# Edge lookups of a fused graph-attention and expert kernel: one in each gap of layers 2 and 3, in place of two in each gap of layer 2

## The edit

A gap of layer 2 now takes one lookup instead of two, and the three gaps of layer 3 take one each. Steps 1 to 6 have 6 x 3 x 2 = 36 lookups in both. In the two turns that fill the pipeline (f is None) nothing changes.

```diff
                 def between():
-                    for _ in range(2):
-                        next(small, None)
+                    next(small, None)

                 for s in range(EX):
...
                     if f is not None and (s >= 1 or not f.begins(1)):
                         layer2(*before(f, s, 1), between if 1 <= s <= 6 else nothing)
...
                     if f is not None and (s >= 2 or not f.begins(1)):
-                        layer3(*before(f, s, 2), nothing)
+                        layer3(*before(f, s, 2), between if 1 <= s <= 6 else nothing)
                     if s == (6 if f is not None else 1):
                         for _ in small:
                             pass
```

## The program it belongs to

```python
# graph attention, n = 6250 nodes, H = 4 heads of 64
ft = (feat @ W).reshape(n, H, OUT)
e_src = jnp.sum(ft * w_att_src, axis=-1, keepdims=True)
e_dst = jnp.sum(ft * w_att_dst, axis=-1, keepdims=True)
e = e_src[src] + e_dst[dst]                  # the term e_dst[dst] is the lookup
e = jnp.where(e >= 0, e, NEG_SLOPE * e)
emax = jax.ops.segment_max(e, dst, num_segments=n)
ex = jnp.exp(e - emax[dst])
a = ex / segment_sum(ex, dst)[dst] * dist
out = jax.ops.segment_sum(ft[src] * a, dst, num_segments=n)
# experts, E = 8
w = softmax(x @ Wr + br)
h = relu(_bn(einsum('bfd,edh->bfeh', x, W1) + b1))
h = relu(_bn(einsum('bfeh,ehk->bfek', h, W2) + b2))
y = einsum('bfeh,ehd->bfed', h, Wo) + bo
return einsum('bfed,fe->bfd', y, w)
```

## Where the time went without the edit

| what | before |
|---|---|
| median of three runs | 1687.49 us |
| profiled execution, its own time | 1689.43 us |
| span in the profile | 1687.8 us |
| TensorE matmuls busy | 1503.7 us (89%), 8408 instructions |
| TensorE weight loads busy | 1301.6 us (77%) |
| VectorE busy | 1204.8 us (71%) |
| ScalarE busy | 777.9 us (46%) |
| lookups, matmuls (L639) | 900, 103.5 us busy |
| chain that ended last | PE 67%, DVE 11%, issue 7%, DMA 6% |
| granted TensorE clock, 801 to 914 us | 1.00 |
| granted TensorE clock, slice from 211 to 253 us | 0.5 |

### One profiled run, no edit

One profiled execution on the slowest core, in us unless ns is written; L12 is line 12 of the kernel. 1 busy time (PEld: TensorE's weight loads), 2 busy tenths in 40 slices (PEclk: granted clock), 3 DMA queues, 4 the chain that ended last, 5 costly groups with the idle time before them and its releaser, 6 DMA issues.

```text
span 1687.8 us, 23954 instructions
## 1 busy us (share of the span) xinstructions
PE 1503.7 (89%) x8408; PEld 1301.6 (77%) x8408; DVE 1204.8 (71%) x2151; ACT 777.9 (46%) x1353; POOL 1038.4 (62%) x925
## 2 busy tenths in 40 slices
PE   2663036999999999999999999999999999999998
PEld 1442035888888888888888888888888888888887
DVE  3333166887888788878887888788778877887751
ACT  1331022545545554555455545554555555455543
POOL 1000776777777777777777777777777777777000
PEclk9787556999999999999999999999999999999999
DMA  3332933444343444344434444444444344433000
GB/s 115 105 104 81 305 103 108 128 109 130 110 127 101 128 111 127 101 128 110 124 105 124 114 117 114 116 121 111 118 113 124 106 123 115 124 103 107 19 1 13
DMA packets 105992, 187.46 MB, mean 111 GB/s; under 512 B 38430, under 2 KB 70427, under 8 KB 105842
## 3 DMA queue, kind: packets, MB, share of 16 engines
q0 software_dynamic: 43664, 121.77, 26.2%
q1 hardware_dynamic: 55264, 57.76, 11.7%
q10 hardware_dynamic: 6944, 6.39, 1.2%
HBM read 172.70 MB, written 14.42 MB: 111 GB/s over the span
## 4 chain that ended last, share of the span: by engine, by line
PE 67%; DVE 11%; issue 7%; DMA 6%; POOL 4%; ACT 3%; SPq 0%; DVEq 0%; ACTq 0%; POOLq 0%
PE bankH L691 34%; PE bankY L720 16%; PE bankE L653 5%; PE bankE L654 5%; POOL gath L558 4%; DMA gath<-in_x 4%; ACT msg_hi L855 3%; DVE onehot L1216 2%; PE bankE L589 2%; PE bankE L685 2%; PE bankB L639 1%; DVE x L1322 1%; PE bankA L671 1%; DVE stats L1276 1%; DVE x L1274 1%
## 5 line engine op out<-in xcount | busy, mean ns | idle before, releaser
L558 POOL DMA_INDIRECT gath<-table,src_win x900 | 1031.1, 1146 | 506.6 <-issue 221.3
L883 ACT ACTIVATE h<-bankH,bn_shift,bn_scale 128x250 f32<-128x250 f32 x800 | 402.2, 553 | 442.6 <-PE bankH L691 442.6
L691 PE MATMUL bankH<-h,w 128*128 128x250 f32 x1600 | 446.8, 398 | 0.0
L720 PE MATMUL bankY<-wo,h 128*125 128x256 f32 x1600 | 378.0, 379 | 1.1 <-DVE x L1322 1.1
L691 PE MATMUL bankH<-xT,w 128*128 128x250 f32 x1600 | 376.9, 378 | 0.0
L1258 DVE TENSOR_TENSOR msg_lo<-gath,msg_hi 128x2340 fp32r<-128x2340 f32 x100 | 259.5, 2595 | 131.4 <-ACT msg_hi L855 131.4
L720 PEld LDWEIGHTS bankY<-wo,h 128*125 128x125 f32 x1600 | 298.0, 188 | 43.2 <-issue 1.4
L855 ACT ACTIVATE msg_hi<-gath 128x2340 fp32r<-128x2340 f32 x100 | 215.4, 2154 | 231.3 <-PE bankE L654 228.3
L691 PEld LDWEIGHTS bankH<-xT,w 128*128 128x128 f32 x1600 | 295.4, 191 | 30.7
L691 PEld LDWEIGHTS bankH<-h,w 128*128 128x128 f32 x1600 | 276.7, 199 | 22.3 <-issue 8.5
L1322 DVE SCALAR_TENSOR_TENSOR x<-bankY,gate,x 125x256 f32<-125x256 f32 x400 | 173.9, 475 | 145.5 <-PE bankY L720 145.5
(11 more groups left out here) (155 smaller groups left out, 883.2 us busy)
## 6 DMA issues: line engine op xcount, KB each, us to landing
onehot_t<-dst_low SPq DMA_DIRECT2D x50, 576.0 KB, 4.0
gath<-table,src_win POOLq DMA_INDIRECT x900, 2.8
x_res<-in_x SPq DMA_DIRECT2D x27, 250.0 KB
table<-gath SPq DMA_DIRECT2D x25, 253.9 KB
out<-x SPq DMA_DIRECT2D x25, 250.0 KB
gath<-in_x SPq DMA_DIRECT2D x23, 250.0 KB
w<-in_L_ffn_W ACTq DMA_DIRECT2D x2, 2048.0 KB, 21.7
wo<-in_L_ffn_Wo ACTq DMA_DIRECT2D x1, 2048.0 KB, 37.9
```

The costliest lines, as they stand in the source:

```text
L558: pool.indirect_dma_start(gath[:, g.slot(u), t, :], None, table, bass.IndirectOffsetOnAxis(src_win[:, g.win, u, t:t + 1], 0)).then_inc(row ...
L691: mm = pe.matmul(target[:, hc * 2 * NT:(hc + 1) * 2 * NT], weights[:, e * KC + c, hc * P:(hc + 1) * P], operand(c), start=(c == 0), stop=( ...
L720: mm = pe.matmul(bankY[0:NT, u * D:(u + 1) * D], h2[:, e % 2, c, u, :], wo[:, e * KC + c, :], start=(c == 0), stop=(c == KC - 1))
L883: ins = act.activation(target[:, e % 2, hc, :, :].rearrange("p u n -> p (u n)"), source[:, hc * 2 * NT:(hc + 1) * 2 * NT], ACT.Relu, bias= ...
```

## Measured

The kernel now needs 0.89% more time.

| what | before | after |
|---|---|---|
| median | 1688.82 us (8 runs) | 1703.34 us (7 runs) |
| range | 1685.51 to 1690.61 us | 1700.92 to 1706.64 us |
| span in the profile | 1687.8 us | 1704.2 us |
| one turn of the loop | 56.65 us | 57.25 us |
| chain that ended last | PE 67%, DVE 11%, issue 7% | PE 84%, issue 2%, DVE 2% |

After the change the kernel takes 1.0089 times as long as before, with a 95% interval of 1.0076 to 1.0102: some 14.5 us more. VectorE's and ScalarE's work is the same. (ScalarE takes the results of layers 1 and 2 out of PSUM, L883; those of layer 3 go to VectorE, L1322.) The turns, measured from one start of the router's matmuls (L671) to the next, are 0.60 us longer, and 23 turns of that are 13.9 us: nearly the whole difference.

What follows compares the result with a forecast made beforehand. TensorE was taken to bound the loop. 36 gaps at 0.13 us make 4.7 us a turn instead of 3.1, 1.6 more; over 23 turns 36 us, less a little for VectorE waits: about 1722 us, between 1688 and 1742.

Steps and rivals of the forecast that it cites:

- TensorE bounds the loop: Loop where the change acts: TensorE waited only 3.3 us in 800 us, all for VectorE, never over 0.5 us at once.
- nearly whole: Loop: whatever a turn gains or loses in TensorE's stream passes almost entirely to the kernel's end time.
- a gap pays for the interruption more than for the lookup: Gaps between layer matmuls: of a pair's 0.17 us, up to 0.14 us is the interruption, the second lookup about 0.03 us.
- layer 3 pays alike: Gaps of layer 3, at 1.73 us for four matmuls, should cost the same as those of layer 2.
- The price of a gap with one lookup: Gaps of layers 2 and 3: between 0.10 and 0.14 us, taken as 0.13 us; 36 gaps make 4.7 us a turn.
- the second lookup's price: Second lookup of a pair in a gap: 0.03 us, from two records that start 0.03 us apart.
- if it scales: Row of 18 lookups at half clock: about 0.06 us each, so 0.03 us at full clock if cost follows the clock.
- The lower bound: Gap with one lookup: at least 0.10 us, some 12 us in all; router's f32 matmuls put one load at 0.096 us.
- The wait for VectorE: TensorE's waits for VectorE in the loop: would give back a little of the 36 us loss, no separate size given.

## Looking back

### Why the prediction was wrong

The kernel took 1703.34 us in place of 1688.82: 14.5 us more, where about 34.5 were forecast. The main cause is the spreading of the lookups. A single lookup between two f32 matmuls costs 0.112 us, the second one of a pair only 0.061 us more. So a turn pays 36 x 0.112 = 4.03 us in place of 18 x 0.172 = 3.10 us, 0.93 us more. Some 0.3 us of that disappeared in a wait of TensorE for VectorE, and the turn grew by 0.60 us.

The prediction said that TensorE bounds the loop and that a turn's gain or loss passes nearly whole to the end. The first half held: 23 turns of 0.60 us are 13.9 of the 14.5 us. "Nearly whole" did not: in every turn TensorE waited for two scans of VectorE at the end of step 6, and what it had lost in the gaps before that point came out of that wait first.

It said that a gap pays for the interruption more than for the lookup, so that 36 gaps of one cost more than 18 of two. The direction held, by less than was said: a first lookup costs 0.112 - 0.061 = 0.051 us more than a further one, where the forecast had 0.13 - 0.03 = 0.10 us. That layer 3 pays alike held too: its gaps cost 0.11 us, and with the pairs moved whole from layer 2 to layer 3 the kernel took 1688.44 us against 1690.2 us.

It was wrong in two terms of the sum, both towards too large a loss. The time, 1703 us, lay between its bounds of 1688 and 1742 us but far from the 1722 us:

- The price of a gap with one lookup, set at 0.13 us, measured 0.112 us. The failed step is the second lookup's price of 0.03 us. It came from the starts of two matmul records 0.03 us apart, and seemed backed by a row of lookups at 0.06 us each at half clock, halved "if it scales". It doesn't: 36 lookups in a row at full clock took 2.20 us, 0.061 us each, as much as at half clock. With 0.06 us for the second, the pair's 0.17 us leave 0.11 us for the first. Over 36 gaps and 23 turns the 0.018 us are 15 us. The lower bound, 0.10 us from the router's matmuls (0.096 us each), was nearer than the figure chosen.
- The wait for VectorE, "a little" in the sum. The list of waits had it with 3.3 us in 14 turns, 0.24 us each, which is 5.5 us over 23 turns. By the starts of the matmuls it was larger, 0.37 us a turn, and 0.09 us were left of it after the change: 0.28 us a turn or 6.4 us of the loss were hidden in it. Two runs show it. With the two transposes that wait for the scans moved behind the next layer, 1.7 us of work later, the kernel with pairs took 1681.94 us and the one with spread lookups 1702.99 us. So the spreading alone costs 21 us, 6.5 more than the change did.

Together: 36 us for the gaps in the forecast, less 15 for the price of a gap, less 6.5 for the wait, is 14.5 us.

The Trainium skill, "Perfetto Trace Analysis", section "Tensor Engine Instruction (MATMUL, LD_WEIGHTS)", says that a matmul's reported start is that of its data prefetch, not of its work in the array. The trace fits that: two lookups start 0.03 us apart in the records of a gap, and 36 of them take 0.061 us each.

What the 0.11 us are is open in part. Lookups of 108 columns in place of 12 cost no more (1703.52 us, the same 0.54 us from one to the next), so they aren't the lookup's streaming. That the f32 weight load behind the lookup is exposed fits this and wasn't isolated. The Trainium skill, "TensorE: Matmul & The Clock Gate", section "LDWEIGHTS (loading the stationary operand)", puts a load of 128 columns at 128 / 1.2, an estimate of 107 ns, which the measured 0.112 us is close to. The lookups' own bf16 loads of 128 columns went by faster, at 0.061 us each in a row. And the same idea had forecast 0.05 to 0.06 us for a lookup between the one-pass matmuls of the aggregation. With the lookups there, one cost 0.17 us and the kernel took 1758.20 us, so the next matmul's load alone does not account for every gap.

### What to carry to other kernels

Price an interruption of a matmul stream by whole distances, from one group to the next of its kind with and without the insert, and never by the distance of two records inside it. In this kernel a small matmul with weights of its own costs most as the first of its group. Where nothing waits for such matmuls early, as here, it pays to gather them in a row, and best where the engine waits anyway: with all 36 lookups in one row right before the wait for the scans the kernel took 1672.83 us against 1690.2 us.

A wait on the bounding engine, however short, belongs in the sum as a number. It hid 0.28 us of new work a turn here. And when TensorE got earlier by the lookups taken out of the layers, about 0.3 us of new waits opened in the aggregations. Read the length of such a wait from starts too: the list of waits showed 0.24 us where the starts, and the run without the wait, gave 0.37 to 0.39.

### What the runs showed of the hardware

- A row of bf16 matmuls of 12 columns, each with its own 128 columns of weights, takes 0.061 us each at a granted clock of 0.50 and of 1.00 alike (the lower and the higher of its two levels, 1.2 and 2.4 GHz). The Trainium skill, "TensorE: Matmul & The Clock Gate", section "Back-to-back issue gap", names about 62 ns for a small matmul with hardware decode off; the trace agrees in size, and no run here shows which way of decoding was on.
- In the gap of two f32 matmuls of 250 columns, a bf16 matmul of 108 columns costs as much as one of 12: 0.11 us. A second one of 12 columns in the same gap costs 0.06 us more.
- Between matmuls that start 0.12 us apart the same small matmul costs 0.17 us, half as much again as between the f32 matmuls of the layers, which take 0.42 us each.
